# One block-diagonal relative product for two heads, 254 stored columns a row, and the constant part added on GpSimd

**Trace summary.** One profiled execution on the slowest core, in us unless ns is written; L12 is line 12 of the kernel. 1 busy time (PEld: TensorE's weight loads), 2 busy tenths in 40 slices (PEclk: granted clock), 3 DMA queues, 4 the chain that ended last, 5 costly groups with the idle time before them and its releaser, 6 DMA issues. The chain is left out here.

```text
span 4859.4 us, 78132 instructions
## 1 busy us (share of the span) xinstructions
PE 4305.6 (89%) x26090; PEld 2297.0 (47%) x26090; DVE 3387.3 (70%) x7327; ACT 2869.8 (59%) x5516; POOL 1409.4 (29%) x1694
## 2 busy tenths in 40 slices
PE   7679999999999999968797859999999999965991
PEld 4345555555555555547464533333333333345661
DVE  5467777777777778737123869999999999935223
ACT  2247777777777777746111216888888888854110
POOL 3334444444444444416102850000000000016005
PEclk9769999999999999988898978999999999987996
DMA  6678888888888888835453751222222222132555
GB/s 213 207 238 259 264 271 251 264 258 272 264 262 265 258 259 262 261 102 196 155 176 118 284 179 53 68 63 64 68 65 62 65 68 68 49 114 103 184 177 155
DMA packets 589436, 846.02 MB, mean 174 GB/s; under 512 B 67895, under 2 KB 467247, under 8 KB 589080
## 3 DMA queue, kind: packets, MB, share of 16 engines
q1 hardware_dynamic: 576792, 808.74, 54.6%
q0 software_dynamic: 12288, 32.80, 2.2%
HBM read 466.57 MB, written 375.41 MB: 173 GB/s over the span
## 5 line engine op out<-in xcount | busy, mean ns | idle before, releaser
L888 ACT ACTIVATE Aa_probs<-Aa_pE 128x512 f32<-128x512 f32 x2048 | 1120.6, 605 | 445.8 <-PE Aa_pE L714 400.1
L813 DVE TENSOR_REDUCE Ba_nm<-Ba_pM 128x1 f32<-128x1024 f32 x1024 | 1204.4, 1218 | 133.6 <-PE Ba_pM L737 133.6
L888 ACT ACTIVATE Ba_probs<-Ba_pE 128x512 f32<-128x512 f32 x2048 | 1065.8, 605 | 238.0 <-PE Ba_pE L691 230.3
L816 DVE TENSOR_REDUCE Aa_mpart<-Aa_pM 128x1 f32<-128x512 f32 x1024 | 704.3, 688 | 385.3 <-PE Aa_pM L749 374.3
L737 PE MATMUL Ba_pM<-Ba_ks,Ba_qs 62*128 62x512 f32 x2048 | 818.7, 473 | 47.8 <-DMA Ba_ks<-kb_parts 44.0
L749 PE MATMUL Aa_pM<-Aa_ks,Aa_qs 62*128 62x512 f32 (+3 forms) x2688 | 839.9, 397 | 5.8 <-DMA Aa_ks<-ka_parts 2.2
L691 PE MATMUL Ba_pE<-Ba_qs,Ba_ks 64*128 64x512 f32 x2048 | 746.8, 446 | 52.9 <-ACT Ba_probs L888 23.2
L699 PE MATMUL Aa_pE<-Aa_qs,Aa_ks 64*128 64x512 f32 (+3 forms) x2048 | 648.4, 376 | 4.6 <-DMA Aa_qs<-maxima 3.0
L691 PEld LDWEIGHTS Ba_pE<-Ba_qs,Ba_ks 64*128 64x128 f32 x2048 | 338.0, 185 | 637.4 <-ACT Ba_probs L888 553.9
L699 PEld LDWEIGHTS Aa_pE<-Aa_qs,Aa_ks 64*128 64x128 f32 x2048 | 336.3, 184 | 509.9 <-ACT Aa_probs L888 491.5
L775 PE MATMUL Aa_pO<-Aa_probs,Aa_vals 128*32 128x512 f32 x4096 | 546.4, 605 | 9.5 <-ACT Aa_probs L888 6.9
(11 more groups left out here) (247 smaller groups left out, 4792.5 us busy)
## 6 DMA issues: line engine op xcount, KB each, us to landing
Aa_bias<-relative_rows SPq DMA_DIRECT2D x512, 384.0 KB, 5.6
relative_rows<-Aa_relsb SPq DMA_DIRECT2D x512, 382.0 KB, 5.5
Aa_qs<-q_parts SPq DMA_DIRECT2D x384, 64.0 KB, 3.8
Aa_ks<-ka_parts SPq DMA_DIRECT2D x192, 128.0 KB, 5.8
Ba_qs<-q_parts SPq DMA_DIRECT2D x384, 64.0 KB, 2.3
Ba_ks<-kb_parts SPq DMA_DIRECT2D x192, 128.0 KB, 4.5
q_parts<-Ap_parts SPq DMA_DIRECT2D x32, 512.0 KB, 2.8
attended<-Aa_osb SPq DMA_DIRECT2D x64, 256.0 KB, 6.2
```

Source lines behind the costliest of these rows:

```text
L813: nc.vector.reduce_max(nm[:, u % 2, at:at + 1], both, AX.X, negate=True).then_inc(s["max_free"], 1)
L816: nc.vector.reduce_max(mpart[:, u % 2, at, 0:1], first, AX.X).then_inc(s["max_free"], 1)
L888: nc.scalar.activation(probs[:, g % 2, HEADS[n], :], pE[:, at_ring["s", g, n] % RING, :], ACT.Exp).then_inc(s["pe_free"], 1)
```

**Old kernel.**

| | before |
| --- | --- |
| median of three runs | 4873.29 us |
| profiled execution, its own time | 4861.18 us |
| its span in the trace | 4859.4 us |
| TensorE busy, share of the span | 4305.6 us, 89% |
| VectorE | 3387.3 us, 70% |
| ScalarE | 2869.8 us, 59% |
| GpSimd | 1409.4 us, 29% |
| from 1000 to 1400 us (in attention A): TensorE, VectorE, ScalarE, GpSimd busy | 399.04, 315.41, 302.40, 191.11 us |
| in the same stretch: granted clock, share of DMA busy | 1.00, 0.87 |

**Reference program.**

```python
q = q * (1.0 / hd) ** 0.5
scores = jnp.einsum('bhqd,bhkd->bhqk', q, k)
pos = jnp.arange(T)
dist = jnp.clip(pos[None, :] - pos[:, None], -MAX_POS + 1, MAX_POS - 1) + MAX_POS - 1
R = E[dist]
bias = jnp.einsum('bhqd,kqd->bhqk', q, R)
scores = scores + bias
attn = jax.nn.softmax(scores, axis=-1)
out = jnp.einsum('bhqk,bhkd->bhqd', attn, v)
```

**Modification.** The odd head's and the even head's relative products of one block of queries become one product over all 128 partitions. Its right-hand side is `rel[:, 2, 254]`, cleared and then filled so that rows from 0 act on the first 254 columns and rows from 64 on the second. A step `g` is therefore two heads and one block, where it was one head and two blocks. The product stands last in the window's order, behind the turned blocks, and ScalarE's copy of it last as well. The 254 columns are stored as they are; the columns beyond them in DRAM are cleared once. GpSimd, instead of lengthening each row ahead of the store, works on the slanted tile after it has been read: it multiplies a 0/1 triangle by the last column and adds the product to the last third of `bias`, two operations of 256 elements a step. VectorE waits for that. The ring of `relsb` has six places instead of four, and a place is written again only when that last addition has been made.

```diff
--- before.py
+++ after.py
@@ -39,7 +39,6 @@
 CT = CHUNK // P
 KT = T // P
 VW = 2 * HD
-REL = NREL - 1 + P
 RELROW = 512
 UNITS = B * G * 2
 HALF = T // 2
@@ -300,12 +299,13 @@
                     zeros, zeroed, buf, rel_rows = clear
                     rows = buf.rearrange("(b h p r) d -> b h p (r d)", b=B, h=2, p=P)
                     sp.dma_start(rows[b, half], zeros[:, 0:rows.shape[3]]).then_inc(zeroed, 16)
-                    left = rel_rows.rearrange("a (b s) p c -> a b p s c", b=B)[half, b, :, :, 0:P + 1]
-                    sp.dma_start(left, zeros[:, 0:2 * (P + 1)].rearrange("p (s c) -> p s c", s=2)).then_inc(zeroed, 16)
+                    rows = rel_rows.rearrange("a (b s) p c -> a b p s c", b=B)[half, b]
+                    for edge in (slice(0, P + 1), slice(P + NREL, RELROW)):
+                        sp.dma_start(rows[:, :, edge], zeros[:, 0:2 * (P + 1)].rearrange("p (s c) -> p s c", s=2)).then_inc(zeroed, 16)
 
                 chunks(sp, ([(2, load)] if A else []) + [(0, store)] + ([(0, clear_rows)] if clear else []))
                 if clear:
-                    sp.wait_ge(clear[1], 2 * 16 * 2 * B)
+                    sp.wait_ge(clear[1], 3 * 16 * 2 * B)
                 for m in range(M):
                     sp.wait_ge(s["parts_out"][m], 16 * 2 * B * (2 if A and m > 1 else 1))
                 for half in range(2):
@@ -438,6 +438,8 @@
 LEAD_TURN = 5
 BANDS = 3
 BIASES = 8
+RELS = 6
+LEAD_TAIL = 16
 SUMS = 2 * 2 * HG * HALF // P
 
 
@@ -457,16 +459,17 @@
     def put(*what):
         found[what] = len(found)
 
-    windows(([(LEAD_REL, 1, lambda g: put("r", g))] if A else [])
-            + [(0, 1, lambda g: put("s", g, 0)), (0, 1, lambda g: put("s", g, 1)),
-               (0, 1, lambda g: put("s", g, 2)), (0, 1, lambda g: put("s", g, 3)),
-               (LEAD_TURN, WIN, lambda g: put("t", g // WIN))])
+    windows([(0, 1, lambda g: put("s", g, 0)), (0, 1, lambda g: put("s", g, 1)),
+             (0, 1, lambda g: put("s", g, 2)), (0, 1, lambda g: put("s", g, 3))]
+            + ([(LEAD_REL, 1, lambda g: put("r", g))] if A else [])
+            + [(LEAD_TURN, WIN, lambda g: put("t", g // WIN))])
     return found
 
 
 def relative_parts(nc, emb, rel, identF):
 
-    s, give_back = semaphores(nc, "e_in e_turned e_copied e_diff e_high e_low e_placed")
+    s, give_back = semaphores(nc, "e_in e_cleared e_turned e_copied e_diff e_high e_low e_placed")
     with ExitStack() as ctx:
         raw = ctx.enter_context(nc.sbuf_tensor("e_raw", [P, 2, HD], F32))
         eT = ctx.enter_context(nc.sbuf_tensor("e_T", [HD, 2 * P], F32))
@@ -478,11 +481,12 @@
             def _(sp):
                 sp.dma_start(raw[:, 0, :], emb[0:P, :]).then_inc(s["e_in"], 16)
                 sp.dma_start(raw[0:NREL - P, 1, :], emb[P:NREL, :]).then_inc(s["e_in"], 16)
+                sp.wait_ge(s["e_cleared"], 1)
                 sp.wait_ge(s["e_low"], 1)
                 for p in range(2):
                     for at, part in enumerate((0, 1, 0)):
                         row = 64 * p + at * HD
-                        sp.dma_start(rel[row:row + HD, :].bitcast(F32),
+                        sp.dma_start(rel[row:row + HD, p, :].bitcast(F32),
                                      parts[:, part, :].bitcast(F32)).then_inc(s["e_placed"], 16)
                 sp.wait_ge(s["e_placed"], 16 * 6)
 
@@ -495,6 +499,7 @@
 
             @block.vector
             def _(dve):
+                nc.vector.memset(rel[:, :, :].bitcast(F32), 0.0).then_inc(s["e_cleared"], 1)
                 dve.wait_ge(s["e_turned"], 1)
                 nc.vector.tensor_copy(eT[:, 0:NREL], pt[0:HD, :, :].rearrange("p a b -> p (a b)")[:, 0:NREL]).then_inc(s["e_copied"], 1)
                 dve.wait_ge(s["e_copied"], 1)
@@ -519,7 +524,7 @@
     names = "pe_full pe_free max_full max_free nm_ready ms_hi ms_ready md_out probs_used ot_copied sums_in inverted rd_out bias_row"
     rings = dict(qs_in=BODY, m_in=BODY, ks_in=3, v_in=2, od_out=2)
     if A:
-        names, rings = names + " far_max tail_ready band_ready", dict(rings, rel_out=4, bias_in=BIASES)
+        names, rings = names + " far_max beyond_set tail_made tail_ready band_ready", dict(rings, rel_out=RELS, bias_in=BIASES)
     s, give_back = semaphores(nc, names, **rings)
     NV = 1 if A else HG
 
@@ -545,8 +550,9 @@
         mT = sb("mT", [2 * HG * 4, P], F32R)
         if A:
             mpart = sb("mpart", [P, 2, HG * 4, 3])
-            rel = sb("rel", [P, NREL2], F32R)
-            relsb = sb("relsb", [P, 4, 2, REL])
+            rel = sb("rel", [P, 2, NREL2], F32R)
+            relsb = sb("relsb", [P, RELS, 2, NREL2])
+            beyond, tails = sb("beyond", [P, P]), sb("tails", [P, 2, P])
             bias = sb("bias", [P, BIASES, 2, 3 * P])
             near = sb("near", [P, BANDS, HG, 4, 3 * P])
             relative_parts(nc, emb, rel, identF)
@@ -571,10 +577,10 @@
         def of_relative(g):
 
             u, j = divmod(g, WIN)
-            return u, 2 * (j // 4) + 1 - j % 2, 2 * ((j % 4) // 2)
+            return u, 2 * (j // 4), j % 4
 
         def relative_of(u, h, qb):
-            return WIN * u + 4 * (h // 2) + 2 * (qb // 2) + 1 - h % 2
+            return WIN * u + 4 * (h // 2) + qb
 
         def reduced(u, h, qb):
 
@@ -617,15 +623,14 @@
                                  V[body, :, jj, :, :].rearrange("p k c -> p (k c)")).then_inc(s["v_in"][jj], 16)
 
                 def store_relative(g):
-                    sp.wait_ge(s["tail_ready"], g + 1)
-                    sp.dma_start(RR[(g // WIN) % 2, 2 * (g % WIN):2 * (g % WIN) + 2, :, P + 1:P + 1 + REL]
-                                 .rearrange("q p c -> p q c"), relsb[:, g % 4, :, :]).then_inc(s["rel_out"][g % 4], 16)
+                    sp.wait_ge(s["pe_free"], at_ring["r", g] + 1)
+                    sp.dma_start(RR[(g // WIN) % 2, 2 * (g % WIN):2 * (g % WIN) + 2, :, P + 1:P + NREL]
+                                 .rearrange("q p c -> p q c"), relsb[:, g % RELS, :, :]).then_inc(s["rel_out"][g % RELS], 16)
 
                 def load_relative(g):
-                    sp.wait_ge(s["rel_out"][g % 4], 16 * (g // 4 + 1))
+                    sp.wait_ge(s["rel_out"][g % RELS], 16 * (g // RELS + 1))
                     if g >= BIASES:
-                        u, h, qb = of_relative(g - BIASES)
-                        sp.wait_ge(s["max_free"], reduced(u, h, qb + 1))
+                        sp.wait_ge(s["max_free"], reduced(*of_relative(g - BIASES)))
                     base = RR[(g // WIN) % 2, 2 * (g % WIN):2 * (g % WIN) + 2, :, :]
                     src = bass.AP(tensor=base.tensor, offset=base.offset + P - 1,
                                   ap=[[RELROW - 1, P], [P * RELROW, 2], [1, 3 * P]])
@@ -754,15 +759,12 @@
 
                 def relative(g):
                     u, h, qb = of_relative(g)
-                    row = 64 * (h % 2)
                     if g % WIN == 0:
                         pe.wait_ge(s["qs_in"][u % BODY], 96 * (u // BODY + 1))
                     wait(pe, s["pe_free"], at_ring["r", g] - RING + 1)
-                    for k in range(2):
-                        last = nc.tensor.matmul(pE[:, at_ring["r", g] % RING, k * NREL2:(k + 1) * NREL2],
-                                                qs[row:row + K2, u % BODY, h // 2, (qb + k) * P:(qb + k + 1) * P],
-                                                rel[row:row + K2, :], start=True, stop=True)
-                    last.then_inc(s["pe_full"], 1)
+                    nc.tensor.matmul(pE[:, at_ring["r", g] % RING, 0:2 * NREL2],
+                                     qs[:, u % BODY, h // 2, qb * P:(qb + 1) * P],
+                                     rel[:, :, :].rearrange("p k c -> p (k c)"), start=True, stop=True).then_inc(s["pe_full"], 1)
 
                 def weigh(g):
                     u, w, (_, jj, _) = place(g)
@@ -785,12 +787,11 @@
                                      ms[:, :, :].rearrange("p s r -> p (s r)").bitcast(F32),
                                      identF[:, :], start=True, stop=True).then_inc(s["pe_full"], 1)
 
-                windows(([(LEAD_REL, 1, relative)] if A else [])
-                        + [(0, 1, scores(0)), (LEAD_MAX, 1, maximum(1, 0)), (0, 1, scores(1)), (LEAD_MAX, 1, maximum(1, 1))]
+                windows([(0, 1, scores(0)), (LEAD_MAX, 1, maximum(1, 0)), (0, 1, scores(1)), (LEAD_MAX, 1, maximum(1, 1))]
                         + ([(0, 1, near_scores(0)), (0, 1, near_scores(1))] if A else [])
                         + ([(-1, 1, weigh)] if A else [])
                         + [(0, 1, scores(2)), (LEAD_MAX, 1, maximum(0, 0)), (0, 1, scores(3)), (LEAD_MAX, 1, maximum(0, 1))]
-                        + ([(0, 1, near_scores(2)), (0, 1, near_scores(3))] if A else [(-1, 1, weigh)])
+                        + ([(0, 1, near_scores(2)), (0, 1, near_scores(3)), (LEAD_REL, 1, relative)] if A else [(-1, 1, weigh)])
                         + [(LEAD_TURN, WIN, turn_max)])
 
             @block.vector
@@ -819,9 +820,9 @@
```

(35 more changed lines are left out.)

**Outcome.** The edit hardly moved the run time (+0.19%).

| | before | after |
| --- | --- | --- |
| median | 4872.6 us (20 runs) | 4883.09 us (20 runs) |
| ratio | | 1.0019, 95% interval 1.001 to 1.0028 |
| profiled execution, its span | 4859.4 us | 4865.9 us |
| attention A, from the first to the last copy of its output | 346.8 to 2132.1: 1785.3 us | 348.0 to 2140.1: 1792.1 us |
| what follows the last copy | 2727.3 us | 2725.8 us |

The interval amounts to 5 to 14 us. Of the 6.5 us between the two profiled spans, the stretch of attention A holds 6.8.

The account below looks back on a forecast made before the run. Attention A was taken as paced by TensorE together with the four score banks. A gain of 0.01 to 0.02 us a window, 5 to 10 us in all, gave 4866 us, between 4830 and 4915 us.

Parts of the forecast that it names:

- It streams as many columns: TensorE, attention A: one matmul of 508 columns replaces two matmuls of 254 and two weight loads, streaming as many columns.
- 0.2 to 0.3 us for it, against 0.25 now: TensorE, each of 512 windows: the joined relative product estimated at 0.2 to 0.3 us, the two present ones about 0.25.
- Nothing runs beside it: TensorE: the joined product takes both halves of the partitions, so nothing runs beside it; no separate size given.
- Most of a difference vanishes in the wait for exponentials: Score banks: of 0 to 0.05 us gained a window, most vanishes waiting for the bank, leaving 0.01 to 0.02.
- The strongest way to the other side: ScalarE's copy stalls on GpSimd's late bias, or the product costs 0.08 us more a window: about 4915 us; slower: 0.28.
- The store shrinks by a third, off the path, and GpSimd has room: Store a third smaller, off the path; GpSimd loses a copy, gains two 256-element operations of about 0.5 us each.

**Why the prediction was wrong.**

A gain of 5 to 10 us was forecast, and the kernel became some 10 us slower (5 to 14). The main cause is the height of the product. A matmul here is of full height when it takes all 128 partitions, and of half height when it takes 64 of them or fewer. The measure is the stretch of attention A, from the first to the last copy of its output. With the full-height product as the only change, this stretch grew from 1785.3 us to 1792.3 us (a pause of 4.9 us taken off, which is told below) and the whole kernel by 0.23% (0.1 to 0.36%, pause included). With everything changed but the product, the stretch was 1785.6 us and the time 0.9997 of before (0.9984 to 1.001).

- **"It streams as many columns": right.** One matmul of 508 columns stands for two of 254, and one weight load for two. The columns were never what it cost.
- **The price of the new product, "0.2 to 0.3 us for it, against 0.25 now": wrong, and this is the step that failed.** The price of before was read from one window with turned blocks (128x128 blocks of the relative term, full height, that TensorE turns into the scores) and put on all 512 windows (a window is 128 keys of the scores). But a product has the price of its neighbours. TensorE needs 0.41 us from the start of the full-height product to the next half-height scores (median 0.42 us over the stretch). An estimate puts 0.21 us of that down to the 508 columns: products one behind another started 0.42 us apart at half this clock. In windows without turned blocks, all half-height before up to the weighing of the values (the exponentials' product with them), the scores of the next window started 0.24 us after the last ones of this, beside the relative product; with the full-height one they start after 0.75 us. The Trainium skill, "TensorEngine Tiling (Array Packing)", Key Properties, says that changing the tiling mode drains TensorE. By that rule the traces agree. Out of the full-height product it takes 0.40 us or more, whether half-height scores or the weighing follow, which is of full height but of another form (32 columns of weights instead of 128). Behind turned blocks, of the product's own form, it starts 0.03 us after the last of them, and the half-height pair 0.20 us after.
- **"Nothing runs beside it": seen, and not priced.** The prediction named this and then put the gain between 0 and 0.05 us a window. The measured loss is 0.035 us in each of some 160 windows without turned blocks (2.779 to 2.814 us with the product alone), 5.6 us in all, and the rest of the 7.0 us in others, such as those of 3.91 us that became 3.95.
- **Most of a difference vanishes in the wait for exponentials: right, but it held for the loss.** The 0.5 us between the scores became 0.05 us at the weighing. In windows with turned blocks, where a gain was expected, it was nil: from one group of turned blocks to the next with the product between them 1.71 us before and 1.71 us after. The product starts 0.17 us sooner behind the full-height blocks and holds up the half-height scores behind it by more than as much. The change of height was there already, on one side of the product or the other.
- **The strongest way to the other side, that ScalarE stalls on GpSimd's late bias or that each window loses 0.08 us, at 4915 us: half of it.** The first did not happen in the steady part. VectorE waited 6.4 us in all for the bias, against 7.3 us before, and with GpSimd's additions left out the stretch did not fall (1793.0 us, a pause of 3.5 us taken off, against 1792.1). The second is what happened, at 0.014 us a window in the mean (7.0 us over 512).
- **The store shrinks by a third, off the path, and GpSimd has room: right.** The share of DMA busy in the stretch fell from 0.83 to 0.76, and with the store so shortened, but the half-height products back, the time was that of before. GpSimd's two operations took 0.62 and 0.73 us instead of the estimated 0.5, and VectorE waited no longer for the bias than before.

The place was tried against the height as well. With the product moved between the first turned blocks and the weighing, the full-height product gave a stretch of 1835.7 us and the half-height pair 1870.1 us (1833.7 and 1862.3 without pauses), where at the place of the change the pair was the shorter one by 6.5 us. Between half-height work the pair is cheaper, and behind full-height work of its own form the single product. Both were far slower than before, since the banks are freed in another order: with the single product the scores came to wait 102.2 us for ScalarE's copy, and with the pair 124.0 us, so that a part of the difference between the two is the ring's.

A second effect, of the rest of the change, is not seen. With the full-height product the stretch takes 1792.1 us with the rest of the change and 1792.3 us without it, and with the half-height pair 1785.6 and 1785.3 us. GpSimd starts its band addition later in some units and leaves VectorE's subtraction alone there (below), but where a later band addition brought this about in the kernel before, the window stayed at 3.91 us. Outside attention A the two profiles differ by 0.3 us together.

**What to carry to other kernels.**

In this kernel two half-height products were cheapest beside other half-height work, and the joined one was dearest there. Before two are joined into one block-diagonal product of full height, look at the form (rows and columns of weights) of what stands before and behind it in each kind of window, and count the changes of form, not the columns alone. Take the price of an instruction from every kind of stage it stands in; one window in sixteen doesn't speak for the others. And a ring of banks can turn a better place on TensorE into a worse wait, so a move is priced with its ring.

**What the hardware showed beyond this.**

VectorE's subtraction of two SBUF tensors, of 16 columns, took 0.17 us by itself. Of its 512 executions in the eight traces, 427 began while a GpSimd instruction ran, and each of these ended 0.03 to 0.04 us after that instruction, whether the time to it was 0.5 or 2.0 us. The other 85 took 0.17 to 0.18 us. In the run with the full-height product alone it once started inside the long one. VectorE, then GpSimd, then TensorE:

```profile
1561.70 0.47 DVE L836 CAST Aa_ms<-Aa_nm 128x16 fp32r<-128x16 f32 x1 [0.25 <-DVE Aa_nm L829]
1562.21 2.03 DVE L838 TENSOR_TENSOR Aa_ms<-Aa_nm,Aa_ms 128x16 fp32r<-128x16 f32 x1
```

```profile
1562.10 2.11 POOL L868 TENSOR_TENSOR Aa_near<-Aa_near,Aa_nm 128x1152 f32<-128x1152 f32 x1
```

```profile
1564.90 0.53 PE L750 MATMUL Aa_pM<-Aa_ks,Aa_qs 62*128 62x512 f32 x1 [1.81 <-DVE Aa_mpart L814]
```

The subtraction ended at 1564.24 us, GpSimd's addition at 1564.21 us. TensorE stood 1.81 us behind it. Its granted clock then fell from 1.00 to 0.50 (from 2.4 to 1.2 GHz) for 6.8 us: it was 0.90 from 1562 to 1566 us and 0.70 in the 10 us from 1566. The window took 8.09 us instead of 4.28 to 4.37. The usual 0.48 us before the change are the same thing with the short addition, of 256 elements: it ran from 1037.90 to 1038.51 us, the subtraction from 1038.07 to 1038.55 us. The Trainium skill, "GPSIMD Engine Reference", section Specifications, lists the SBUF interface as shared with VectorE, with contention for VectorE's instructions with two SBUF inputs. The traces agree: 0.17 us alone, 0.48 to 2.03 us beside GpSimd.

This pause is no accident of one execution. In four of the eight traces the subtraction of this same unit took 2.03 us, and the pauses came to 2.0 to 7.8 us. All six kernels in which VectorE clears `rel`, one instruction more than before, show an idle 0.25 us before the cast of this unit, the first line above; the kernel before and the one with only the band addition made later show none. In four of the six GpSimd's short addition then began first, the cast ended with it, and the subtraction met the long one. In the other two, the changed kernel and the one with only the half-height pair put back, GpSimd was still at its new additions. Why VectorE idles there is not shown.

TensorE's products on different halves of the partitions do not start in the order of the program. In the kernel before, the first scores, which follow both relative products in the program and use the other half, started at 1007.59 us, the second relative product at 1007.81 us.
